# A two-layer graph attention kernel: the second graph's x turned by DMA from fp16 halves instead of by TensorE

## The chip, the cores and the metric

The kernel runs on one core of a Trainium2 chip. The metric is the device time of one execution in microseconds (us), median of the runs. The engines are named as in the profile: PE is TensorE (matrix products), PEld its weight loads, DVE is VectorE, ACT is ScalarE, POOL is GpSimd, SP is SyncE, which here only issues DMAs (SPq is its queue).

## What is computed

Eight graphs of 1024 nodes with 256 features go through two attention layers (k = 0, 1). The reference, cut to its core:

```python
for k in range(L):
    q = jnp.einsum('bnd,fd->bnf', x, Wq[k]) + bq[k]
    kk = jnp.einsum('bnd,fd->bnf', x, Wk[k]) + bk[k]
    scores = jnp.einsum('bof,bif->boi', q, kk) / SCALE
    scores = jnp.where(mask, -1e10, scores)        # mask = rel_edges == 0
    attn = jnp.where(mask, 0.0, softmax(scores, axis=2))
    ctx = jnp.einsum('boi,bid->bod', attn, x)
    ctx = jnp.einsum('bnd,ed->bne', ctx, Wc[k])
    x = layer_norm(x + ctx, ln_g[k], ln_b[k])
```

## The kernel before

Every fp32 operand of a product is scaled by a power of two and split into two fp16 halves, a high and a low one, and a product is three fp16 products (high high, high low, low high). The context and the output weights are folded: z = x Wc is made first, and ctx is attn times z.

**Stages and steps.** The graphs go in pairs (p = 0 to 3). A stage is one layer of one graph, so a pair has four: stage 0 is the first graph's first layer, stage 1 the second graph's first layer, stages 2 and 3 the second layers. A stage has eight steps, one for each tile of 128 rows; step g = 8 s + t. The first eight steps (`FIRST`) come once; then `BODY` (steps 8 to 39) runs once per pair and holds the next pair's stage 0 as its last eight steps. Every engine has its own program, written by a function `step`, and they meet at semaphores. The order is written out by hand; nothing is scheduled by a planner.

**One step g.** PE makes the scores of tile g into `scores_ps` (6 products, from L1187), then the projection groups that the table lists for this step (`FIRST_SCHEDULE` for the first eight steps, `SCHEDULE` after them), then the context product of tile g - 3 (24 products, L1229 to L1231). DVE adds the penalty and takes the row maximum (`masked_scores`, L965, called "the mask of tile g" below), then makes the low halves of the probabilities of tile g - 1 (L981), then the low halves of the step's projections (L825 and L837), then `y` and the statistics of tile g - 4, then penalties (L331) that turn adjacency rows into additive masks. ACT takes what PE projected (high halves, L695 to L708), then `exp_bias` (L750) and the exponential (L753) of tile g, then the high halves of tile g (L773). POOL makes some early penalties and the layer norm (L630 to L644). SP loads adjacency rows and x, and turns the halves of each probability tile through the DMA's crossbar (L471, `DMA_TRANSPOSE landing<-halves`).

**Buffers that couple the engines.** There is one `scores_ps`, one `masked_scores` and one `probs_ps`. PE's scores of tile g + 1 wait for the mask of tile g. The mask of tile g + 1 waits for the exponential of tile g. The exponential of tile g waits for the low halves of tile g - 1, which DVE makes behind the mask of tile g.

**x transposed.** The projections need x transposed, in `xT`, as halves, in four chunks of two tiles. It is made in one of two ways. (a) Groups `("xT", j, s)`: PE transposes the fp32 rows (L1132, 8 of them for two chunks), ACT takes the high halves out of PSUM (L703) and DVE the low ones (L837, `xT<-proj_ps`). (b) `halve_x`: ACT makes the high halves of the untransposed rows (L731), DVE the low ones (L941, `x_halves<-nodes`), and SP turns both with one DMA (`turn_x`, L481), into `xT`. ACT's part stands in step g - 1 right behind the exponential, DVE's at the head of step g ahead of the mask of tile g, SP's in step g ahead of the turn of tile g - 1. `x_halves` has two buffers, so ACT's part for a chunk waits for the landing of the chunk two before. Way (a) is used for the first two graphs (the first one ahead of the steps, the second one in steps 3 and 4), way (b) for every later stage, by the tables `HALVED`.

**x scale.** Both ways need the power of two `x_up` of the graph. For the second graph it comes out of the group `("peak", 1, 0)` in step 1 (L814 to L898). The scale of the second layers (`layer_scale`) is made by DVE at the end of step 5, and POOL's products of it (L581 on) stand ahead of its first layer norm.

Of the kernel before, what the change touches and what calls it, by code (L numbers as in the profile page):

```python
# [28 lines left out]
def gnn_kernel(nc, x, adj, wq, bq, wk, bk, wc, ln_g, ln_b, out):  # L29
# [11 lines left out]
    L, F, _ = wq.shape  # L41
    TILES = N // P
# [4 lines left out]
    STAGES = 2 * L  # L47
# [13 lines left out]

    HALVED = ({0: 0, 1: 1, 3: 2, 4: 3}, {0: 0, 1: 1, 3: 2, 5: 3})

    AHEAD = [("wqk", 0), ("xT", 0), ("xT", 1), ("xT", 2), ("xT", 3), ("q", 0), ("k", 0), ("k", 1), ("q", 1)]
    BEHIND = [("reach", 0), ("wc", 0)]
    FIRST_SCHEDULE = [[], [("z", 0, 0), ("z", 1, 0), ("peak", 1, 0)],
# [3 lines left out]


    PEAKS = {4: ("peak", 0, 0), 6: ("peak", 1, 0)}
    FIRST_Q = AHEAD.index(("q", 0))
    FIRST_GROUPS = len(AHEAD + BEHIND)

# [30 lines left out]
    with ctx:  # L106
        def sb(name, shape, dt=fp32):
            return ctx.enter_context(nc.sbuf_tensor(name, shape, dt))
# [4 lines left out]
        def sem(name):  # L113
            return ctx.enter_context(nc.semaphore(name))

        def split(name, shape):
            return sb(name + "_high", shape, fp16), sb(name + "_low", shape, fp16)
# [21 lines left out]
        xT = sb("xT", [P, TILES, 2, DT, P], fp16)  # L139
        x_halves = [sb(f"x_halves{r}", [P, 2, 2, D], fp16) for r in range(2)]  # L140
        q = [split(f"q{s}", [P, N]) for s in range(2)]
        k = [split(f"k{s}", [P, N]) for s in range(2)]
        z = [sb(f"z{s}", [P, TILES, 2, D], fp16) for s in range(2)]
# [75 lines left out]
        xT_landed = [sem(f"xT_landed{j}") for j in range(TILES // 2)]  # L219
# [133 lines left out]
        def stage_groups(last, s):  # L353
            return [group for t in range(TILES) for group in scheduled(last, s, t)]

        def groups_ahead(last, s):
            return FIRST_GROUPS + sum(len(stage_groups(last, r)) for r in range(s))

        def groups_of(last, g):
            s, t = g // TILES, g % TILES  # L360
            made = stage_groups(last, s)
            first = [(kind, j, 0, len(AHEAD) + i) for i, (kind, j) in enumerate(BEHIND)] if g == 0 else []
            return first + [(kind, j, on, groups_ahead(last, s) + made.index((kind, j, on)))
# [10 lines left out]
        def highs_with(p, last, s, n):  # L374
            first = [(kind, j, 0) for kind, j in AHEAD + BEHIND]
            kinds = [kind for kind, _, _ in first + [group for r in range(STAGES + 1)
                                                     for group in stage_groups(last, r)]]
            return p * (PAIR_GROUPS - 2) + sum(kind not in SPREAD for kind in kinds[:n + 1])
# [9 lines left out]

        AHEAD_GROUPS = [(kind, j, 0, i) for i, (kind, j) in enumerate(AHEAD)]

        def split_with(last, kind, j, s):

            if s == 0 and (kind, j) in AHEAD + BEHIND:
                return (AHEAD + BEHIND).index((kind, j)) + 1
            made_in = s if (kind, j, s) in stage_groups(last, s) else s - 1
            return groups_ahead(last, made_in) + stage_groups(last, made_in).index((kind, j, s)) + 1


        def halved_in(last, g):
            s, t = g // TILES, g % TILES  # L400
            if s == 0 or last and s + 1 >= STAGES:
                return []
            chunk = HALVED[(s + 1) // 2 % L].get(t)
            return [] if chunk is None else [(chunk, s + 1)]

        def step_behind(p, g):
            return (p, g + 1) if g + 1 < STEPS + TILES else (p + 1, TILES)

        def halved_behind(p, g):

            q, h = step_behind(p, g)
            return [(q, j, of) for j, of in halved_in(q == PAIRS - 1, h)] if q < PAIRS else []


        def halved(p, s, j):
            return TILES // 2 * (STAGES * p + s - 2) + j


        def xT_read(p, last, s, j):
# [248 lines left out]
        def _(act):  # L668
# [65 lines left out]
            def step(p, last, g):  # L734
# [23 lines left out]
                for of_p, j, of in halved_behind(p, g):  # L758
                    halve_x(of_p, of, j)
# [33 lines left out]
        def _(dve):  # L793
# [151 lines left out]
            def step(p, last, g):  # L945
                s, t = g // TILES, g % TILES
                u, v = g - LAG - 1, g - 2
                for j, of in halved_in(last, g):
                    halve_x(p, of, j)
# [137 lines left out]
        def _(pe):  # L1087
# [11 lines left out]
            def projection(p, last, kind, j, s, n):  # L1099
# [3 lines left out]
                if kind in ("q", "k", "z"):  # L1103
                    chunks = [j] if kind == "z" else [2 * j, 2 * j + 1]
                    for c in chunks:
                        if p == 0 and s < 2:
                            free = max(free, split_with(last, "xT", c, s))
                        else:
                            pe.wait_ge(xT_landed[c], 16 * (STAGES * p + s - 1))
                if s == 0 and kind in ("q", "z"):  # L1110

                    free = max(free, split_with(last, "wqk" if kind == "q" else "wc", 0, 0))
# [21 lines left out]
                elif kind == "z":  # L1134
                    high_low_w = wcT[layer]
                    for a in range(2):
                        c = 2 * j + a
# [151 lines left out]
```

## Time and profile before

| | us |
|---|---|
| median of 3 runs | 707.39 (704.95 to 707.4) |
| the profiled execution | 706.49 |
| its span, first to last instruction | 704.7 |
| PE busy | 688.6 (98%) |
| DVE busy | 632.1 (90%) |
| ACT busy | 510.1 (72%) |
| POOL busy | 478.1 (68%) |
| the DMA queue of the hardware, share of 16 engines | 83.6% |

The span is what the trace shows, and 1.8 us lie outside it. A busy share is an average over the whole; the stretch that the change touches is some 50 us long. Matmuls overlap in the records, so PE's busy time is its presence and not its peak. PE's products stand at 0.11 us from start to start for 256 columns and 0.22 us for 512.

### The profile page before, as it was taken

To read this page: it belongs to the slowest core of one execution; us is meant where nothing else is said; L and a number is where in the kernel's file an instruction comes from. 1 tells how busy PE (TensorE), PEld (TensorE's weight loads), DVE (VectorE), ACT (ScalarE), POOL (GpSimd) and SP (SyncE) were. 2 spreads that over 40 slices of the span, in tenths; PEclk is the share of its full clock that TensorE was granted. 3 is DMA by queue.
4 is the path that set the end of the run, shared out by engine and by line. 5 is a ranking of instruction groups with operands and counts; after the bars stand their busy time and mean duration, and the time that the engine had idled before them with its cause. 6 is when DMAs were issued, how large, how long until landed. Compare 5 with 4: busy or idle time off the path is not lost.

```text
span 704.7 us, 14761 instructions
## 1 busy us (share of the span) xinstructions
PE 688.6 (98%) x5113; PEld 503.5 (71%) x5113; DVE 632.1 (90%) x1293; ACT 510.1 (72%) x832; POOL 478.1 (68%) x806
## 2 busy tenths in 40 slices
PE   8799999999999999999999999999999999999996
PEld 7476677777677777767777677777767777776775
DVE  5899898999999998999999899899999999888887
ACT  4677688777776788877776878877777677777662
POOL 3646776777766767667667676676766666767676
PEclk9999999999999999999999999999999999999999
DMA  8696689789999889899999997998999986566464
GB/s 326 217 219 135 146 218 235 172 179 204 225 204 225 186 184 229 172 211 190 221 212 194 205 204 193 229 174 179 221 206 205 205 191 134 120 138 133 106 150 120
DMA packets 351298, 134.15 MB, mean 190 GB/s; under 512 B 325492, under 2 KB 342904, under 8 KB 351224
## 3 DMA queue, kind: packets, MB, share of 16 engines
q1 hardware_dynamic: 349936, 131.63, 83.6%
q10 hardware_dynamic: 1128, 1.05, 0.4%
q8 instruction: 41, 0.67, 0.4%
q0 software_dynamic: 160, 0.52, 0.2%
q14 instruction: 33, 0.27, 0.1%
HBM read 43.52 MB, written 8.39 MB: 74 GB/s over the span
## 4 chain that ended last, share of the span: by engine, by line
PE 88%; DVE 5%; issue 3%; POOL 2%; ACT 2%; POOLq 0%; DVEq 0%; ACTq 0%
PE proj_ps L1091 22%; PE ctx_ps L1231 14%; PE ctx_ps L1230 14%; PE ctx_ps L1229 14%; PE scores_ps L1187 7%; PE scores_ps L1188 7%; PE scores_ps L1190 7%; DVE masked_scores L965 1%; PE ctx_ps L1091 1%; DVE halves L981 1%; POOL nodes L644 1%; ACT probs_ps L753 1%; PE scores_ps L1237 0%; POOL centred L641 0%; POOL normed L638 0%
## 5 line engine op out<-in xcount | busy, mean ns | idle before, releaser
L1229 PE MATMUL ctx_ps<-z,landing 128*128 128x256 f16 x1024 | 279.3, 273 | 0.2 <-DVE y L1009 0.2
L1230 PE MATMUL ctx_ps<-z,landing 128*128 128x256 f16 x1024 | 279.2, 273 | 0.0
L1231 PE MATMUL ctx_ps<-z,landing 128*128 128x256 f16 x1024 | 279.2, 273 | 0.0
L965 DVE CUSTOM_DVE_ANT_0 masked_scores<-scores_ps,penalty 128x1024 f32<-128x1024 f32 x128 | 155.9, 1218 | 29.6 <-PE scores_ps L1190 27.5
L753 ACT ACTIVATE probs_ps<-masked_scores,exp_bias,minus_scale 128x1024 f32<-128x1024 f32 x127 | 153.5, 1208 | 4.2
L981 DVE SCALAR_TENSOR_TENSOR halves<-probs_ps,halves 128x1024 f16<-128x1024 f32 x127 | 154.8, 1219 | 0.0
L773 ACT ACTIVATE halves<-probs_ps 128x1024 f16<-128x1024 f32 x127 | 128.7, 1013 | 2.2
L630 POOL TENSOR_TENSOR var_eps<-moments,eps 128x1 f32<-128x1 f32 x124 | 28.2, 227 | 149.5 <-DVE moments L1032 149.5
L1229 PEld LDWEIGHTS ctx_ps<-z,landing 128*128 128x128 f16 x1024 | 100.0, 98 | 19.0 <-DVE y L1009 0.7
L1230 PEld LDWEIGHTS ctx_ps<-z,landing 128*128 128x128 f16 x1024 | 100.0, 98 | 18.2
L1231 PEld LDWEIGHTS ctx_ps<-z,landing 128*128 128x128 f16 x1024 | 100.0, 98 | 11.8
L1187 PE MATMUL scores_ps<-k_high,q_high 128*128 128x512 f16 x256 | 97.2, 380 | 2.7 <-DVE neg_max L965 2.3
L644 POOL TENSOR_TENSOR nodes<-centred,shift 128x256 f32<-128x256 f32 x124 | 90.9, 733 | 9.7
L1188 PE MATMUL scores_ps<-k_low,q_high 128*128 128x512 f16 x256 | 97.1, 379 | 0.0
L641 POOL TENSOR_TENSOR centred<-normed,gain 128x256 f32<-128x256 f32 x124 | 90.3, 728 | 9.7
L750 ACT ACTIVATE exp_bias<-neg_max,exp_scale 128x1 f32<-128x1 f32 x128 | 37.7, 295 | 77.0 <-DVE halves L981 62.7
L1091 PE MATMUL proj_ps<-wcT_high,xT 128*128 128x256 f16 x488 | 90.1, 274 | 0.0
L633 POOL TENSOR_TENSOR rstd<-var_eps,minus_half 128x1 f32<-128x1 f32 x124 | 77.8, 628 | 9.7
L638 POOL TENSOR_TENSOR normed<-centred,rstd 128x256 f32<-128x256 f32 x124 | 76.6, 618 | 9.8
L635 POOL TENSOR_TENSOR centred<-y,moments 128x256 f32<-128x256 f32 x124 | 82.9, 669 | 0.0
L695 ACT ACTIVATE proj_ps<-proj_ps,b_up 128x512 f32<-128x512 f32 x62 | 41.0, 661 | 48.6 <-PE proj_ps L1091 48.4
L1190 PE MATMUL scores_ps<-k_high,q_low 128*128 128x512 f16 x256 | 76.2, 379 | 0.0
(137 smaller groups left out, 1034.7 us busy)
## 6 DMA issues: line engine op xcount, KB each, us to landing
adj_in<-in_adj SPq DMA_DIRECT2D x56, 512.0 KB, 4.6
nodes<-in_x SPq DMA_DIRECT2D x32, 256.0 KB, 3.4
out<-nodes SPq DMA_DIRECT2D x31, 256.0 KB, 2.8
nodes<-in_adj SPq DMA_DIRECT2D x8, 512.0 KB, 8.3
landing<-halves SPq DMA_TRANSPOSE x127, 3.8
xT<-x_halves SPq DMA_TRANSPOSE x56, 3.9
landing<-in_L_gnn_Wc ACTq DMA_DIRECT2D x2, 256.0 KB, 8.4
landing<-in_L_gnn_Wq ACTq DMA_DIRECT2D x2, 128.0 KB, 5.8
```

Source lines behind the costliest of these rows:

```text
L644: nc.gpsimd.tensor_tensor(nodes[node_set(p, s)][:, t, :], centred[:, :], shift[:, layer, :], ALU.add).then_inc(nodes_made, 1)
L753: nc.scalar.activation(late_probs if late else probs_ps[:, :], masked_scores[:, :], ACT.Exp, bias=exp_bias[:, r:r + 1], scale=minus_scale[ ...
L773: nc.scalar.activation(halves16[g % HALVES][:, 0, :], probs_ps[:, :], ACT.Identity, scale=UP).then_inc(highs16_made, 1)
L965: nc.vector.tensor_tensor_reduce(out=masked_scores[:, :], in0=scores_ps[:, :], in1=penalty[s % 2][:, t, :], scale=-1.0 / SCALE, scalar=3e3 ...
L981: nc.vector.scalar_tensor_tensor(out=halves16[r][:, 1, :], in0=probs_ps[:, :], scalar=UP, in1=halves16[r][:, 0, :], op0=ALU.mult, op1=ALU. ...
L1091: last = nc.tensor.matmul(ps, a, b, start=i == 0, stop=i == len(terms) - 1)
L1187: nc.tensor.matmul(ps, qh[:, rows], kh[:, cols], start=True, stop=False)
L1188: nc.tensor.matmul(ps, qh[:, rows], kl[:, cols], start=False, stop=False)
L1190: done = nc.tensor.matmul(ps, ql[:, rows], kh[:, cols], start=False, stop=True)
L1229: nc.tensor.matmul(ps, high, zz[:, i, 0, :], start=i == 0, stop=False)
L1230: nc.tensor.matmul(ps, high, zz[:, i, 1, :], start=False, stop=False)
L1231: done = nc.tensor.matmul(ps, low, zz[:, i, 0, :], start=False, stop=i == TILES - 1)
```

## The change

```diff
+    HALVED_FIRST = {2: 0, 3: 1, 4: 2, 5: 3}
     FIRST_SCHEDULE = [[], [("z", 0, 0), ("z", 1, 0), ("peak", 1, 0)],
                       [("z", 2, 0), ("z", 3, 0), ("wqk", 1, 0), ("wc", 1, 0)],
-                      [("xT", 0, 1), ("xT", 1, 1)], [("xT", 2, 1), ("xT", 3, 1)], [("z", 0, 1), ("z", 1, 1)],
-                      [("q", 0, 1), ("k", 0, 1)], [("k", 1, 1)]]
+                      [], [("z", 0, 1)], [("z", 1, 1), ("q", 0, 1)], [("k", 0, 1)], [("k", 1, 1)]]
...
         def halved_in(last, g):
             s, t = g // TILES, g % TILES
-            if s == 0 or last and s + 1 >= STAGES:
+            if last and s + 1 >= STAGES:
                 return []
-            chunk = HALVED[(s + 1) // 2 % L].get(t)
+            chunk = (HALVED_FIRST if s == 0 else HALVED[(s + 1) // 2 % L]).get(t)
...
         def halved_behind(p, g):
 
+            if p == 0 and g + 1 < TILES:
+                return [(0, j, of) for j, of in halved_in(False, g + 1)]
...
         def halved(p, s, j):
-            return TILES // 2 * (STAGES * p + s - 2) + j
+            return TILES // 2 * (STAGES * p + s - 1) + j
...
-                        if p == 0 and s < 2:
+                        if p == 0 and s == 0:
                             free = max(free, split_with(last, "xT", c, s))
                         else:
-                            pe.wait_ge(xT_landed[c], 16 * (STAGES * p + s - 1))
+                            pe.wait_ge(xT_landed[c], 16 * (STAGES * p + s))
```

The second graph's x now goes way (b): DVE's `halve_x` of chunks 0 to 3 stands at the head of steps 2 to 5, ACT's in steps 1 to 4, SP's `turn_x` in steps 2 to 5. PE's 16 transposes, ACT's 4 high halves out of PSUM and DVE's 4 low ones go. The second graph's groups stood in steps 5 (z, z), 6 (q, k) and 7 (k); now they stand in steps 4 (z), 5 (z, q), 6 (k) and 7 (k). Nothing behind step 7 moves, but for the counts in the waits. In the changed file every line behind the new waits' place stands two further down (L965 is L967, L941 is L943, L731 is L733).

DVE, steps 3 and 4: from the penalty behind step 2's work to the mask of tile 4. `xT<-proj_ps` are the low halves of way (a), `x_halves<-nodes` those of way (b). Before:

```order
L331 TENSOR_SCALAR penalty<-nodes 128x1024 [waits adj_arrived5]
L965 ISA masked_scores,neg_max<-scores_ps,penalty 128x1024 [waits scores_made,probs_made,penalties]
L965 ISA neg_max 128x1
L981 SCALAR_TENSOR_TENSOR halves_2<-probs_ps,halves_2 128x1024 [waits highs16_made]
L837 SCALAR_TENSOR_TENSOR xT<-proj_ps,x_up,xT 128x2x256 [waits scale_step,proj_high] x2
L994 RECIPROCAL inverse<-row_sum 128x2 [waits probs_made]
L998 TENSOR_SCALAR has_edge<-neg_max,z_down 128x2 [waits z_scaled]
L1017 TENSOR_TENSOR weight<-inverse,has_edge 128x2 [waits inverted]
L331 TENSOR_SCALAR penalty<-nodes 128x1024 [waits adj_arrived7]
L965 ISA masked_scores,neg_max<-scores_ps,penalty 128x1024 [waits scores_made,probs_made,early_penalties]
```

and now:

```order
L331 TENSOR_SCALAR penalty<-nodes 128x1024 [waits adj_arrived5]
L943 SCALAR_TENSOR_TENSOR x_halves<-nodes,x_up,x_halves 128x2x256 [waits scale_step,x_highs_made]
L967 ISA masked_scores,neg_max<-scores_ps,penalty 128x1024 [waits scores_made,probs_made,penalties]
L967 ISA neg_max 128x1
L983 SCALAR_TENSOR_TENSOR halves_2<-probs_ps,halves_2 128x1024 [waits highs16_made]
L996 RECIPROCAL inverse<-row_sum 128x2 [waits probs_made]
L1000 TENSOR_SCALAR has_edge<-neg_max,z_down 128x2 [waits z_scaled]
L1019 TENSOR_TENSOR weight<-inverse,has_edge 128x2 [waits inverted]
L331 TENSOR_SCALAR penalty<-nodes 128x1024 [waits adj_arrived7]
L943 SCALAR_TENSOR_TENSOR x_halves<-nodes,x_up,x_halves 128x2x256 [waits scale_step,x_highs_made]
L967 ISA masked_scores,neg_max<-scores_ps,penalty 128x1024 [waits scores_made,probs_made,early_penalties]
```

The pair of low halves out of PSUM behind the mask of tile 3 is gone; one low half from `nodes` stands ahead of each mask, and it waits for ACT (`x_highs_made`).

ACT, steps 2 and 3: from the bias of tile 2 on. Before:

```order
L750 ACTIVATE exp_bias<-neg_max,exp_scale 128x1 [waits qk_scaled,lows16_made,masked]
L753 ACTIVATE probs_ps,row_sum<-masked_scores,exp_bias,minus_scale 128x1024 [waits bias_ready]
L773 ACTIVATE halves_2<-probs_ps 128x1024 [waits probs_made]
L703 ACTIVATE xT<-proj_ps,x_up 128x2x256 [waits scale_step,proj_made] x2
L750 ACTIVATE exp_bias<-neg_max,exp_scale 128x1 [waits qk_scaled,lows16_made,masked]
```

and now:

```order
L752 ACTIVATE exp_bias<-neg_max,exp_scale 128x1 [waits qk_scaled,lows16_made,masked]
L755 ACTIVATE probs_ps,row_sum<-masked_scores,exp_bias,minus_scale 128x1024 [waits bias_ready]
L733 ACTIVATE x_halves<-nodes,x_up 128x2x256 [waits scale_step,x_in11]
L775 ACTIVATE halves_2<-probs_ps 128x1024 [waits probs_made]
L752 ACTIVATE exp_bias<-neg_max,exp_scale 128x1 [waits qk_scaled,lows16_made,masked]
L755 ACTIVATE probs_ps,row_sum<-masked_scores,exp_bias,minus_scale 128x1024 [waits bias_ready]
L733 ACTIVATE x_halves<-nodes,x_up 128x2x256 [waits xT_landed0,scale_step,x_in12]
```

A high half stands between each exponential and the high halves of the same tile; the first two chunks' have only x and its scale to wait for, the third also the landing of chunk 0.

PE, step 4: the end of the scores of tile 4, what is projected in that step, and (before) the first product of the context. Before:

```order
L1190 MATMUL scores_ps<-k_high,q_low 128x512 x2
L1132 MATMUL proj_ps<-ident,nodes 128x128 [waits x_in12,proj_split]
L1132 MATMUL proj_ps<-ident,nodes 128x128 x3
L1132 MATMUL proj_ps<-ident,nodes 128x128 [waits x_in13,proj_split]
L1132 MATMUL proj_ps<-ident,nodes 128x128 x3
L1229 MATMUL ctx_ps<-z,landing 128x256 [waits transposed1]
```

and now:

```order
L1192 MATMUL scores_ps<-k_high,q_low 128x512 x2
L1093 MATMUL proj_ps<-wcT_high,xT 128x256 [waits proj_split,xT_landed0]
L1093 MATMUL proj_ps<-wcT_low,xT 128x256
L1093 MATMUL proj_ps<-wcT_high,xT 128x256 x2
L1093 MATMUL proj_ps<-wcT_low,xT 128x256
L1093 MATMUL proj_ps<-wcT_high,xT 128x256 x2
L1093 MATMUL proj_ps<-wcT_low,xT 128x256
L1093 MATMUL proj_ps<-wcT_high,xT 128x256 x2
L1093 MATMUL proj_ps<-wcT_low,xT 128x256
L1093 MATMUL proj_ps<-wcT_high,xT 128x256
L1231 MATMUL ctx_ps<-z,landing 128x256 [waits transposed1]
```

The eight transposes are gone, and the z group of chunk 0 (12 products), which waits for the DMA that turned the chunk, stands in their place.

## Rows read from the trace of the kernel before

**Rows 1.** Who waited for whom on PE, whole span: us in total, times, longest.

```profile
PE scores_ps L1187 <- DVE neg_max L965: 2.3, 3, 0.9
PE proj_ps L1132 <- DVE wqk_low L837: 0.8, 1, 0.8
```

**Rows 2.** Two stretches: length, busy PE, PEld, DVE, ACT, POOL, granted clock, DMA share, GB/s.

```profile
34.84:75.67 40.83, 39.14 (x294) 28.39 (x292) 40.52 (x77) 28.62 (x46) 24.45 (x38) 1.00 0.73 163
80.00:680.00 600.00, 600.00 (x4487) 438.04 (x4486) 543.95 (x1109) 452.40 (x736) 415.49 (x715) 1.00 0.88 190
```

**Rows 3.** DVE in time: start, duration, line, operation. Masks of tiles 2 to 9.

```profile
35.44 1.22 DVE L965 CUSTOM_DVE_ANT_0 masked_scores<-scores_ps,penalty 128x1024 f32<-128x1024 f32 x1
...
41.68 1.21 DVE L965 CUSTOM_DVE_ANT_0 masked_scores<-scores_ps,penalty 128x1024 f32<-128x1024 f32 x1
...
46.27 1.22 DVE L965 CUSTOM_DVE_ANT_0 masked_scores<-scores_ps,penalty 128x1024 f32<-128x1024 f32 x1
...
51.40 1.19 DVE L965 CUSTOM_DVE_ANT_0 masked_scores<-scores_ps,penalty 128x1024 f32<-128x1024 f32 x1
...
58.15 1.23 DVE L965 CUSTOM_DVE_ANT_0 masked_scores<-scores_ps,penalty 128x1024 f32<-128x1024 f32 x1
...
64.31 1.18 DVE L965 CUSTOM_DVE_ANT_0 masked_scores<-scores_ps,penalty 128x1024 f32<-128x1024 f32 x1
...
71.83 1.21 DVE L965 CUSTOM_DVE_ANT_0 masked_scores<-scores_ps,penalty 128x1024 f32<-128x1024 f32 x1
...
77.97 1.21 DVE L965 CUSTOM_DVE_ANT_0 masked_scores<-scores_ps,penalty 128x1024 f32<-128x1024 f32 x1
```

**Rows 4.** DVE in time, what stands between those masks and bears on the change.

```profile
34.71 0.15 DVE L896 TENSOR_SCALAR x_up<-exponent 128x1 int32<-128x1 int32 x1
...
40.23 1.53 DVE L331 TENSOR_SCALAR penalty<-nodes 128x1024 bf16<-128x1024 int32 x1
...
43.96 1.40 DVE L837 SCALAR_TENSOR_TENSOR xT<-proj_ps,x_up,xT 128x512 f16<-128x512 f32 x2
...
61.03 0.68 DVE L825 TENSOR_TENSOR k_low<-proj_ps,k_high 128x512 f16<-128x512 f32 x1
...
70.79 1.12 DVE L941 SCALAR_TENSOR_TENSOR x_halves<-nodes,x_up,x_halves 128x512 f16<-128x512 f32 x1
```

**Rows 5.** A later step with way (b), DVE: from mask to mask.

```profile
82.20 1.23 DVE L965 CUSTOM_DVE_ANT_0 masked_scores<-scores_ps,penalty 128x1024 f32<-128x1024 f32 x1
...
86.96 0.75 DVE L941 SCALAR_TENSOR_TENSOR x_halves<-nodes,x_up,x_halves 128x512 f16<-128x512 f32 x1 [0.72 <-ACT x_halves L731]
87.62 1.22 DVE L965 CUSTOM_DVE_ANT_0 masked_scores<-scores_ps,penalty 128x1024 f32<-128x1024 f32 x1
```

**Rows 6.** The same step, ACT: the high half of x.

```profile
86.22 0.70 ACT L731 ACTIVATE x_halves<-nodes,x_up 128x512 f16<-128x512 f32 x1
```

**Rows 7.** POOL in time: two penalties, first product of the second scale, nodes of tile 3.

```profile
36.58 7.22 POOL L331 TENSOR_SCALAR penalty<-adj_in 128x1024 bf16<-128x1024 int32 x2
58.30 0.19 POOL L581 TENSOR_TENSOR qk_up<-x_up,w_qk_up 128x1 f32<-128x1 f32 x1 [14.50 <-DVE x_down L898]
...
75.42 0.72 POOL L644 TENSOR_TENSOR nodes<-centred,shift 128x256 f32<-128x256 f32 x1
```

**Rows 8.** PE in time: step 4 to the scores of tile 5; scores of tile 10.

```profile
43.48 0.38 PE L1187 MATMUL scores_ps<-k_high,q_high 128*128 128x512 f16 x1
...
44.77 1.29 PE L1132 MATMUL proj_ps<-ident,nodes 128*128 128x128 f32 x8
45.90 0.27 PE L1229 MATMUL ctx_ps<-z,landing 128*128 128x256 f16 x1
...
48.52 0.38 PE L1187 MATMUL scores_ps<-k_high,q_high 128*128 128x512 f16 x1
...
79.24 0.39 PE L1187 MATMUL scores_ps<-k_high,q_high 128*128 128x512 f16 x1 [0.74 <-DVE neg_max L965]
```

**Rows 9.** The 56 turns of x (`xT<-x_halves`), whole span: from issue to landing.

```profile
DMA to landing us min/median/max: 2.7/3.9/6.0
```

## Prediction

> **What bounds the kernel now.** I read who waited for PE, then two stretches, then the time order of DVE around the change. Behind 80 us PE is never idle (600.00 busy of 600.00 us), DVE works 543.95 of them [rows 2]. There PE sets the pace, and a delay met before 80 us is carried to the end: the question is only when PE begins the scores of tile 10, at 79.24 before [rows 8]. Ahead of that PE waits: 2.3 us in three places for the row maximum that DVE makes, and 0.83 us at the transposes of x for a projection bank [rows 1]. In the stretch of the change, 34.84 to 75.67, DVE has work for 40.52 of 40.83 us [rows 2]. So two engines are full in the first eight steps, and DVE is the one that PE waits for at the end of them: the scores of tile 10 stand 1.27 us behind the start of the mask of tile 9 [rows 3, 8], with PE idle 0.74 before. The sum is made in starts of the masks, m2 to m9, which were 35.44, 41.68, 46.27, 51.40, 58.15, 64.31, 71.83 and 77.97 [rows 3].
>
> **PE's part.** Eight transposes take 45.90 - 44.77 = 1.13 us [rows 8], sixteen 2.26. They go, and with them the wait of 0.83. The z, q and k groups are as many as before. What PE saves is worth something only where DVE isn't later.
>
> **DVE's part, in work.** Gone are two pairs of low halves out of PSUM, 1.40 a pair [rows 4], about 2.7 in all since neighbours overlap. Added are four low halves of x from SBUF. One costs 87.62 - 86.96 = 0.66 from its start to the mask's [rows 5], and 71.83 - 70.79 = 1.04 in a slower case [rows 3, 4]. Work alone makes the sum 4 x 0.66 - 2.7 = 0 to 4 x 1.04 - 2.7 = +1.5. But work isn't all. The removed halves stood behind the mask, where what they needed was ready; the new ones stand ahead of the mask and wait for ACT's high half, which stands behind the exponential. That closes a ring: mask of tile g, low halves of g - 1, exponential of g, high half of x, low half of x, mask of g + 1. A later step shows its length with nothing else in it: 87.62 - 82.20 = 5.42 us, with DVE idle 0.72 for ACT's high half [rows 5, 6]. Steps 3 and 4 took 4.59 and 5.13 [rows 3].
>
> **Mask by mask.** Chunk 0: the scale ends at 34.86 [rows 4], ACT's half takes 0.70 [rows 6], DVE's starts at 35.66, and m2 is 36.32, +0.88. Step 2 has the same work on DVE as before, so it ends at 41.68 + 0.88 = 42.56, long after ACT's half of chunk 1. The new low half then costs 0.66 or 1.04; POOL runs a penalty there (its two last from 36.58 to 43.80 [rows 7]) and the DVE penalty beside the same POOL work is drawn out to 1.53 [rows 4], so I take the slow price, 1.04: m3 = 43.60, +1.92. Step 3: DVE's own work has shrunk, but the ring holds: m4 = 43.60 + 5.42 = 49.02, +2.75. Step 4, the ring again: m5 = 54.44, +3.04. Chunk 3's high half needs the landing of chunk 1, whose turn is issued from 43.6 on; 6.0 us is the longest landing of 56 [rows 9], against some 53 when it is wanted: hidden. Step 5 has no half of x on DVE's head of step 6 and the same number of low halves (z and q for z and z), 58.15 - 51.40 = 6.75 as before: m6 = 61.19, +3.04. Step 6 loses one low half (k alone for q and k), 0.60 of the 0.68 record [rows 4]: 6.16 - 0.60, m7 = 66.75, +2.44. Step 7 is as it was, 7.52: m8 = 74.27, +2.44. For m9 another route comes last. POOL's layer norms start behind the second layer's scale, which DVE makes at the end of step 5: 58.30 before [rows 7], +3.04 now. POOL works through four tiles without a break until 76.14 [rows 7], and ACT's half of x for the next stage waits for tile 3. That gives m9 = 77.97 + 3.04 = 81.01, while the ring alone would give 80.2. Scores of tile 10: 81.01 + 1.27 = 82.28, **+3.04 us**.
>
> **Is PE in time for these masks?** A step costs it 1.29 for scores (44.77 - 43.48), 2.62 for the context (48.52 - 45.90) [rows 8] and 1.30 for a group. Tile 4's scores start at m3 + 1.28 = 44.88, tile 5's at 50.30 (m4), tile 6's at 56.8 by PE's own work, tile 7's at 62.5 (m6), tile 8's at 68.0 (m7), tile 9's at 75.6 (m8), where PE alone would be ready at 73.2. So PE isn't late for any mask, and its 2.26 us less go into more idle time, about 2.4 us of it ahead of tile 4's scores.
>
> A fall of PE's clock there costs nothing either: the next four steps leave 2.3 us of room ahead of tile 9's scores. The four turns add to SP's queue, each behind two adjacency loads and ahead of a probability turn. Chunks 2 and 3 are wanted by the k group of step 7, at about 63.8; chunk 3 is halved at 54.4. That is 9 us for an issue and a landing of at most 6.0 [rows 9]: hidden, unless the queue is blocked for over 3 us.
>
> **A rule against a row.** The DVE penalty at 40.23 took 1.53 us although a POOL penalty ran from about 40.2 to 43.80 [rows 4, 7]: slowed, not stopped. The Trainium skill ("SBUF — State Buffer", section "SBUF: two separate sides") says that the port pair shared by VectorE and GpSimd is an exclusive lock, that an operation with two SBUF inputs takes it, and that "the other fully blocks". By that rule the half of chunk 1 would begin only when POOL's penalty is over; the trace here speaks against it for the penalty, and has no such half beside a POOL penalty.
>
> **The rivals.** (1) The forecast, ring and POOL route: +3.04, with bounds of +2.2 (0.66 for chunk 1, and POOL less disturbed by DVE) and +3.9; **59%**. (2) The other side: PE's work sets the end after all, because DVE's order has room that I don't see. Then the 2.26 us of transposes and up to 0.83 of wait come off: 706.5 - 2.3 = 704.2. It decides if the masks of tiles 3 to 5 are less than 1 us later than before. Against it: DVE's 40.52 of 40.83 [rows 2]. **6%**. (3) Only DVE's work counts, since ACT's halves come early: 0.9 for chunk 0 and 0 to 0.4 for the rest, +0.3 to +1.3, 707.2; against it stands the 0.72 of waiting in rows 5. **15%**. (4) Chunk 1's half waits for the end of POOL's penalty at 43.80 and is done at 44.46: m3 0.86 later than I have it, +3.9, 710.4. This is what the lock of that section would do here. **7%**. (5) SP's queue blocks: turns of x and of probabilities land over 3 us late, the k group of step 7 or the context waits, m8 goes with it, +4 to +5, 711. For it: the DMA share rises with four turns more in a stretch that holds 0.73 already [rows 2]. **13%**. That the change doesn't do what it says is excluded by the order of instructions: the four halves and turns stand where the tables put them.
>
> **The numbers.** The profiled execution took 706.49 us (span 704.7). With +3.04 it is 709.5. The median of the three runs, 707.39, lies 0.9 above it and would give 710.4; the lowest is 704.95. I take 709.7. The range holds cases 1, 3, 4 and most of 5, and reaches half a microsecond further for the scatter of the runs: 706.8 to 712.0. About 0.5% (3.5 us) is what a measurement of this kernel can tell from no change. The forecast lies inside that by a little: some 13 of case 1's 59, most of case 4 and most of case 5 lie above it, 29 in all. Faster by over 0.5% would need case 2 with all of its 3.1 us and a lucky median: 3. The rest, 68, is within 0.5%.
>
> **What would show each step.** DVE: m2 near 36.3 and m3 near 43.6; steps 3 and 4 from mask to mask 5.4 us each, with a wait of DVE for `x_halves` of ACT at chunks 2 and 3 (1.6 and 0.4). If these waits are missing, case 3 is right. POOL's first product of the second scale near 61.3, m9 near 81.0, PE's scores of tile 10 near 82.3, and no PE idle behind that. PE: 16 transposes fewer, a wait for `neg_max` of over 2 us ahead of tile 4's scores. PE waiting for the turns of x would be case 5; the half of chunk 1 over 1.2 us long, case 4. The prediction is wrong if the scores of tile 10 start before 80.5 or after 83.5, or if PE has new idle time behind 85.

## The result, and the profile after

The changed kernel takes 708.41 us (median of 14 runs, 706.99 to 709.6) against 706.41 us of the kernel before (14 runs, 704.92 to 708.61): a ratio of 1.0027, 95% interval 1.0018 to 1.0036. It is slower by 1.9 us, within the half per cent. The forecast was 709.7 us, with a difference of +3.04; the sign and the mechanism held, the difference was too large by half (the trace of the kernel after shows +2.10 where the forecast had 3.04).

VectorE (DVE) in time, kernel after, answering to [rows 3, 4]: start, duration, line, operation, and in brackets how long DVE was idle ahead of it and for whom.

```profile
35.62 0.75 DVE L943 SCALAR_TENSOR_TENSOR x_halves<-nodes,x_up,x_halves 128x512 f16<-128x512 f32 x1 [0.19 <-ACT x_halves L733]
36.28 1.22 DVE L967 CUSTOM_DVE_ANT_0 masked_scores<-scores_ps,penalty 128x1024 f32<-128x1024 f32 x1
...
41.07 1.06 DVE L331 TENSOR_SCALAR penalty<-nodes 128x1024 bf16<-128x1024 int32 x1
42.05 0.74 DVE L943 SCALAR_TENSOR_TENSOR x_halves<-nodes,x_up,x_halves 128x512 f16<-128x512 f32 x1
42.71 1.21 DVE L967 CUSTOM_DVE_ANT_0 masked_scores<-scores_ps,penalty 128x1024 f32<-128x1024 f32 x1
...
47.46 0.75 DVE L943 SCALAR_TENSOR_TENSOR x_halves<-nodes,x_up,x_halves 128x512 f16<-128x512 f32 x1 [1.40 <-ACT x_halves L733]
48.13 1.22 DVE L967 CUSTOM_DVE_ANT_0 masked_scores<-scores_ps,penalty 128x1024 f32<-128x1024 f32 x1
...
52.88 0.75 DVE L943 SCALAR_TENSOR_TENSOR x_halves<-nodes,x_up,x_halves 128x512 f16<-128x512 f32 x1 [0.26 <-ACT x_halves L733]
53.55 1.22 DVE L967 CUSTOM_DVE_ANT_0 masked_scores<-scores_ps,penalty 128x1024 f32<-128x1024 f32 x1
...
64.08 2.21 DVE L331 TENSOR_SCALAR penalty<-nodes 128x1024 bf16<-128x1024 int32 x2
...
78.95 1.12 DVE L943 SCALAR_TENSOR_TENSOR x_halves<-nodes,x_up,x_halves 128x512 f16<-128x512 f32 x1 [1.09 <-ACT x_halves L733]
79.99 1.21 DVE L967 CUSTOM_DVE_ANT_0 masked_scores<-scores_ps,penalty 128x1024 f32<-128x1024 f32 x1
```

The new halves stand ahead of the masks of tiles 2 to 5, and DVE waits for ScalarE's part before three of the four, longest (1.40 us) at chunk 2. Steps 3 and 4 are 48.13 - 42.71 = 5.42 and 53.55 - 48.13 = 5.42 us from mask to mask, where they were 4.59 and 5.13 [rows 3].

The same stretch of the kernel after as [rows 2] showed of before, same columns:

```profile
34.84:75.67 40.83, 35.62 (x262) 24.83 (x260) 38.75 (x72) 26.67 (x43) 22.97 (x35) 1.00 0.89 182
```

TensorE (PE) is busy 35.62 us in place of 39.14, and DVE 38.75 in place of 40.52: both wait more than before. Who waited on PE, whole span (us in total, times, longest), beside [rows 1]:

```profile
PE scores_ps L1189 <- DVE neg_max L967: 4.3, 5, 1.4
...
PE scores_ps L1189 <- DVE k_low L827: 1.4, 2, 1.1
...
PE ctx_ps L1231 <- DVE z L839: 0.9, 1, 0.9
...
PE ctx_ps L1231 <- DMA landing<-halves: 0.3, 1, 0.3
```

Waits for the row maximum rose from 2.3 to 4.3 us, and those for the low halves of `k` from 0.4 us in one place to 1.4 in two. The wait for the low halves of `z` is new, and so is one for a turned probability tile. The PE work saved, 2.26 us, went into waiting. The longest wait for a row maximum is ahead of the scores of tile 4:

```profile
44.08 0.38 PE L1189 MATMUL scores_ps<-k_high,q_high 128*128 128x512 f16 x1 [1.39 <-DVE neg_max L967]
```

GpSimd (POOL) gets the second layers' scale at 60.49 in place of 58.30 [rows 7]:

```profile
60.49 0.19 POOL L583 TENSOR_TENSOR qk_up<-x_up,w_qk_up 128x1 f32<-128x1 f32 x1 [16.31 <-DVE x_down L900]
```

### The profile page after: what moved, and what is told of

Its sections match the earlier page's. It is cut to its first block, busy times and chain, and to the rows that moved or that the text cites. A ratio compares the mean times of both kernels' runs of the same rounds, so it can differ in the third digit from the quotient of the medians.

```text
span 706.7 us, 14741 instructions
## 1 busy us (share of the span) xinstructions
PE 686.4 (97%) x5097; PEld 501.4 (71%) x5097; DVE 632.6 (90%) x1293; ACT 509.7 (72%) x832; POOL 480.8 (68%) x806
## 3 DMA queue, kind: packets, MB, share of 16 engines
q10 hardware_dynamic: 1128, 1.05, 0.5%
## 4 chain that ended last, share of the span: by engine, by line
PE 87%; DVE 5%; issue 3%; POOL 2%; ACT 2%; POOLq 0%; ACTq 0%; DVEq 0%
PE proj_ps L1093 22%; PE ctx_ps L1233 14%; PE ctx_ps L1231 14%; PE ctx_ps L1232 14%; PE scores_ps L1189 7%; PE scores_ps L1192 7%; PE scores_ps L1190 7%; DVE masked_scores L967 2%; DVE halves L983 1%; PE ctx_ps L1093 1%; POOL nodes L646 1%; PE scores_ps L1239 0%; POOL centred L643 0%; POOL normed L640 0%; ACT x_halves L733 0%
## 5 line engine op out<-in xcount | busy, mean ns | idle before, releaser
L967 DVE CUSTOM_DVE_ANT_0 masked_scores<-scores_ps,penalty 128x1024 f32<-128x1024 f32 x128 | 156.0, 1219 | 29.2 <-PE scores_ps L1192 26.9
L635 POOL TENSOR_TENSOR rstd<-var_eps,minus_half 128x1 f32<-128x1 f32 x124 | 79.8, 643 | 9.7
L1093 PE MATMUL proj_ps<-xT,wqk_high 128*128 128x512 f16 x248 | 73.8, 379 | 0.6 <-DVE xT L839 0.6
```

The costliest lines, as they stand in the source:

```text
L967: nc.vector.tensor_tensor_reduce(out=masked_scores[:, :], in0=scores_ps[:, :], in1=penalty[s % 2][:, t, :], scale=-1.0 / SCALE, scalar=3e3 ...
L1093: last = nc.tensor.matmul(ps, a, b, start=i == 0, stop=i == len(terms) - 1)
```

## How the runs are compared

Profiled executions differ ahead of the change, as the last section shows: the DVE penalty that stands in front of the mask of tile 2 began anywhere from 33.45 to 36.88 us. So each trace is read from the start of that penalty, P (34.84 before, 34.74 after). "Trace" in the table is the span less P, against 704.7 - 34.84 = 669.86 of before; "timed" is the measured ratio less one, times 706.3 us, with its interval. Then the distances from mask to mask, step 2 (m2 to m3) to step 8 (m8 to m9).

| kernel | trace | timed | P to m2 | 2 | 3 | 4 | 5 | 6 | 7 | 8 |
|---|---|---|---|---|---|---|---|---|---|---|
| before | 0 | 0 | 0.60 | 6.24 | 4.59 | 5.13 | 6.75 | 6.16 | 7.52 | 6.14 |
| after | +2.10 | +1.9 (1.3 to 2.5) | 1.54 | 6.43 | 5.42 | 5.42 | 6.79 | 5.96 | 7.54 | 6.15 |
| `low_behind` | +0.32 | +0.6 (-0.1 to 1.2) | 0.60 | 6.24 | 4.23 | 5.36 | 7.42 | 5.95 | 7.52 | 6.14 |
| `act_ahead` | +1.69 | +0.8 (0.1 to 1.5) | 1.54 | 6.43 | 4.23 | 6.25 | 6.79 | 5.96 | 7.52 | 6.14 |
| `act_behind` | +6.36 | +5.5 (4.5 to 6.5) | 3.25 | 6.84 | 6.47 | 6.47 | 6.78 | 5.97 | 7.53 | 6.15 |
| `pe_kept` | +2.11 | +2.8 (1.8 to 3.7) | 1.54 | 6.43 | 5.41 | 5.42 | 6.85 | 5.94 | 7.53 | 6.13 |
| `groups_back` | +2.31 | +1.8 (1.0 to 2.5) | 1.54 | 6.44 | 5.41 | 5.42 | 6.79 | 6.16 | 7.53 | 6.15 |
| `weights_step3` | +1.91 | +1.7 (1.1 to 2.3) | 1.54 | 6.20 | 5.42 | 5.42 | 6.79 | 5.96 | 7.53 | 6.16 |
| `scale_step3` | -1.36 | -1.7 (-2.3 to -1.1) | 1.54 | 6.43 | 5.52 | 5.42 | 5.20 | 5.03 | 6.05 | 5.42 |
| `before_scale3` | -0.86 | -0.6 (-1.1 to 0.1) | 0.60 | 6.25 | 6.19 | 5.14 | 5.46 | 5.90 | 6.57 | 5.42 |
| `behind_scale3` | -1.94 | -1.9 (-2.6 to -1.2) | 0.60 | 6.24 | 5.54 | 5.08 | 5.85 | 5.19 | 6.42 | 5.42 |
| `pool14_scale3` | -1.16 | -1.6 (-2.2 to -1.0) | 1.54 | 6.43 | 5.58 | 5.42 | 5.20 | 5.04 | 6.05 | 5.43 |

## The experiments

**The ring, opened on VectorE's side (`low_behind`).** DVE's low halves of x go behind the mask and the probability halves of the same step:

```diff
             def step(p, last, g):
-                for j, of in halved_in(last, g):
-                    halve_x(p, of, j)
+                if s > 0:
+                    for j, of in halved_in(last, g):
+                        halve_x(p, of, j)
...
+                if s == 0:
+                    for j, of in halved_in(last, g):
+                        halve_x(p, of, j)
                 if p == 0 and g == 1:
                     graph_peak(1)
```

> The changed kernel, with VectorE's low halves of x of steps 2 to 5 behind the mask and the probability halves of the step in place of ahead of the mask. Theory: the work is the same, the ring is open, so only the added work of about 0.6 us is left: mask of tile 3 near 42.0, tile 4 near 46.2, tile 5 near 51.3, tile 6 near 58.8; the end 1.5 us earlier than in the changed kernel, near 706.9. Rival (later landings of x delay the z, q and k groups, since each turn is issued later): TensorE waits for x in steps 4 to 7 and the time is 708.4 or more.

Measured 706.7 us, ratio 1.0008 (0.9998 to 1.0017). Step 3 is 4.23 us in place of 5.42, DVE reaches m2 at once, and the work of the last half turns up in step 5 (7.42). The rest, +0.3 us, is what is left when the work of way (b) replaces that of way (a). So the place ahead of the mask, and not the halves, the DMAs or the tables, makes 1.8 of the 2.1 us of the trace (1.3 of the 1.9 as timed). The 0.3 holds some luck: step 2 got one half more (0.66 us) and kept its 6.24 us, since DVE's penalty ahead of m3 now met less of POOL's and took 0.82 us in place of 1.53 [rows 4]:

```profile
41.82 0.82 DVE L331 TENSOR_SCALAR penalty<-nodes 128x1024 bf16<-128x1024 int32 x1
```

**Opened on ScalarE's side (`act_ahead`).** ScalarE makes the high halves of chunks 1 to 3 ahead of bias and exponential:

```diff
                 if p > 0 or g > 0:
                     projections(p, groups_of(last, g))
+                if p == 0 and 2 <= g < 5:
+                    for of_p, j, of in halved_behind(p, g):
+                        halve_x(of_p, of, j)
```

(and not again behind the exponential).

> The changed kernel, with ScalarE's high halves of chunks 1 to 3 moved ahead of the bias and the exponential of steps 2, 3 and 4 (chunk 0 stays behind the exponential). Theory (the ring mask, low halves, exponential, high half of x, low half of x, next mask sets steps 3 and 4): VectorE no longer waits 1.40 and 0.26 us for x_halves; the mask of tile 4 comes near 46.9 us in place of 48.13, of tile 5 near 52.0 in place of 53.55, the scores of tile 10 and the end 1.5 us earlier than in the changed kernel, near 706.9 us. Rival (TensorE or the landings of the turned x set the stretch): the masks of tiles 4 and 5 stay where they are, and the time stays at 708.4.

Measured 707.02 us, ratio 1.0011 (1.0001 to 1.0021). Step 3 falls to 4.23 us as expected: the ring is gone there. Step 4 didn't, it rose to 6.25. ScalarE in `act_ahead`, same columns as above:

```profile
49.49 0.72 ACT L733 ACTIVATE x_halves<-nodes,x_up 128x512 f16<-128x512 f32 x1 [2.43 <-DMA xT<-x_halves]
...
50.44 1.21 ACT L758 ACTIVATE probs_ps<-masked_scores,exp_bias,minus_scale 128x1024 f32<-128x1024 f32 x1
```

Chunk 3's half may only begin when chunk 1 has landed, since `x_halves` has two buffers, and now the exponential of tile 4 stood behind that wait of 2.43 us. A landing that had been hidden became a new link, and the trace gains 0.4 us and not the 1.5 expected. The timed 707.02 us is close to the 706.9 expected all the same, but not for the reason given. The timed gain against the changed kernel (1.1 us) is larger than the trace's; whether the landing came earlier in other executions was not looked at.

**The ring, made longer (`act_behind`).** ScalarE's halves of x one place later, behind the 0.92 us of the probabilities' high halves:

```diff
+                if p == 0 and 1 <= g < 5:
+                    for of_p, j, of in halved_behind(p, g):
+                        halve_x(of_p, of, j)
                 for graph, j in peaks_in(p, last, g):
                     chunk_peak(graph, j)
```

(and no longer right behind the exponential).

> The changed kernel, with ScalarE's high halves of x of steps 1 to 4 one place later: behind the high halves of the probabilities (0.92 us) in place of right behind the exponential. Theory (ring): 0.9 us more for chunk 0, none for chunk 1 (VectorE comes to it late), 0.9 each for chunks 2 and 3: steps 3 and 4 take 6.3 us each from mask to mask in place of 5.4, and the end is 2.7 us later, 711.1. Rival (the ring has room): 708.4.

Measured 712.38 us, ratio 1.0078 (1.0064 to 1.0092): +4 us against the changed kernel, more than the 2.7 expected. Steps 3 and 4 went from 5.42 to 6.47 each, 1.05 for the 0.92 that were put in. At chunk 0 m2 came 1.71 later, not 0.9, and step 2, where nothing was expected, grew by 0.41. DVE in `act_behind`:

```profile
36.10 1.60 DVE L947 SCALAR_TENSOR_TENSOR x_halves<-nodes,x_up,x_halves 128x512 f16<-128x512 f32 x1 [1.04 <-ACT x_halves L733]
37.63 1.21 DVE L971 CUSTOM_DVE_ANT_0 masked_scores<-scores_ps,penalty 128x1024 f32<-128x1024 f32 x1
...
42.42 1.47 DVE L331 TENSOR_SCALAR penalty<-nodes 128x1024 bf16<-128x1024 int32 x1
```

and POOL in `act_behind`:

```profile
36.12 7.23 POOL L331 TENSOR_SCALAR penalty<-adj_in 128x1024 bf16<-128x1024 int32 x2
```

The half waited 0.85 us longer and then met the beginning of a POOL penalty, which drew it out from 0.75 to 1.60. The 0.41 of step 2 are DVE's penalty, 1.47 us for 1.06: it ran into the end of POOL's second one (43.35).

**TensorE's saving (`pe_kept`).** The 16 transposes kept as idle work in the changed kernel:

```diff
                 elif kind == "z":
+                    if p == 0 and s == 1 and j < 2:
+                        for a in range(4):
+                            for d in range(DT):
+                                nc.tensor.transpose(bank_as(n, kind)[:, a % 2, d * P:(d + 1) * P],
+                                                    nodes[s][:, 4 * j + a, d * P:(d + 1) * P], ident[:, :])
```

> The changed kernel, with the 16 transposes of x on TensorE kept as idle work: 8 ahead of the products of the first z group in step 4 and 8 ahead of the second in step 5, into the bank that those products overwrite. Theory (TensorE has room ahead of the scores of tiles 7 to 9): the masks of tiles 3 to 9 stay within 0.1 us, and the time stays at 708.4. Rival (TensorE's work sets the stretch, and its saving was what kept the loss small): 2.26 us more, 710.7.

Measured 708.63 us, ratio 1.0039 (1.0026 to 1.0052): 0.2 us above the changed kernel by the medians and 0.8 by the ratios, whose intervals overlap (five runs). From P to m9 and to the end the trace is the changed kernel's within 0.01 us, and steps 2 to 8 within 0.06. By the trace the work that the change takes off PE is worth nothing there; the rival's 2.3 us more is excluded by the runs too.

**The tables alone (`groups_back`).** The changed kernel with the groups in their old steps:

```diff
-                      [], [("z", 0, 1)], [("z", 1, 1), ("q", 0, 1)], [("k", 0, 1)], [("k", 1, 1)]]
+                      [], [], [("z", 0, 1), ("z", 1, 1)], [("q", 0, 1), ("k", 0, 1)], [("k", 1, 1)]]
```

> The changed kernel, with the second graph's groups back in their old steps: z and z in step 5, q and k in step 6, k in step 7. Theory (the halves of x ahead of the mask cost the time, the spread of the groups is worth little): masks of tiles 4 to 6 as in the changed kernel, tile 7 later by the 0.6 us of one more low half, the end 0 to 0.6 us later, 708.4 to 709.0. Rival (the groups in step 4, which wait for a landing, are what delays the stretch): 1 us or more earlier, 707.4 or less.

Measured 708.43 us, ratio 1.0025 (1.0014 to 1.0036): as the changed kernel. Step 6 gets 0.2 us back (0.6 was expected), no other step moves. The spread of z, q and k is neither cause nor cure.

**Filling the wait of step 3 (`weights_step3`).** The second layer's weight groups from step 2 into step 3:

```diff
-                      [("z", 2, 0), ("z", 3, 0), ("wqk", 1, 0), ("wc", 1, 0)],
-                      [], [("z", 0, 1)], [("z", 1, 1), ("q", 0, 1)], [("k", 0, 1)], [("k", 1, 1)]]
+                      [("z", 2, 0), ("z", 3, 0)],
+                      [("wqk", 1, 0), ("wc", 1, 0)], [("z", 0, 1)], [("z", 1, 1), ("q", 0, 1)], [("k", 0, 1)], [("k", 1, 1)]]
...
-                    sp.wait_ge(proj_made, WIDE)
+                    sp.wait_ge(proj_made, WIDE + 2)
```

> The changed kernel, with the second layer's two weight groups (8 transposes, two high and two low halves) in step 3 in place of step 2, where VectorE now waits 1.40 us. Theory (VectorE's work of step 2 plus the wait of step 3 set the mask of tile 4): the mask of tile 3 comes 1.3 us earlier, step 3 stays at 5.4 us since the work fits into the wait, and the end is 1.3 us earlier, 707.1. Rival (the delay is set by the landings or by TensorE): 708.4.

Measured 708.07 us, ratio 1.0024 (1.0015 to 1.0033). A miss: the 1.3 us fit into step 3 as expected (5.42), but step 2 fell by 0.23, not by 1.3. DVE in `weights_step3`:

```profile
40.75 1.37 DVE L331 TENSOR_SCALAR penalty<-nodes 128x1024 bf16<-128x1024 int32 x1
42.04 1.51 DVE L943 SCALAR_TENSOR_TENSOR x_halves<-nodes,x_up,x_halves 128x512 f16<-128x512 f32 x1
43.47 1.21 DVE L967 CUSTOM_DVE_ANT_0 masked_scores<-scores_ps,penalty 128x1024 f32<-128x1024 f32 x1
```

With less work ahead of them, DVE's penalty and half of x moved into the passage from one POOL penalty to the next and took 1.37 and 1.51 us in place of 1.06 and 0.74. The ring of step 2 (5.42) would have allowed only 1.0 anyhow, which I had overlooked.

**The second scale in step 3 (`scale_step3`).**

```diff
-                if p == 0 and g == 5:
+                if p == 0 and g == 3:
                     layer_scale()
```

> The changed kernel, with VectorE's seven instructions of the second layers' scale at the end of step 3 (where VectorE waits 1.40 us for ScalarE) in place of the end of step 5. Theory (VectorE's work and waits add up until the mask of tile 9, and GpSimd's norms follow that scale): the wait swallows 1.4 of the 1.6 us, the mask of tile 6 comes near 58.9 in place of 60.34, GpSimd starts its norms 12 us earlier, and the end is 1.4 to 1.7 us earlier, near 706.9. Rival (the ring alone sets the masks up to tile 9, whatever VectorE does between): no change, 708.4.

Measured 704.58 us, ratio 0.9976 (0.9967 to 0.9985): 3.6 us better than the changed kernel by the ratios, twice what was expected, and 1.7 better than the kernel before. Step 3 grows by 0.10 and step 5 shrinks by 1.59, so the wait swallowed 1.5 us as the theory said. But steps 6, 7 and 8 also shrink, by 0.93, 1.49 and 0.73; in all m9 is 4.64 us earlier from P, of which 3.46 reached the end. DVE in `scale_step3`:

```profile
63.61 1.32 DVE L331 TENSOR_SCALAR penalty<-nodes 128x1024 bf16<-128x1024 int32 x2
...
69.07 1.27 DVE L331 TENSOR_SCALAR penalty<-nodes 128x1024 bf16<-128x1024 int32 x2
70.36 0.72 DVE L943 SCALAR_TENSOR_TENSOR x_halves<-nodes,x_up,x_halves 128x512 f16<-128x512 f32 x1
```

and POOL in `scale_step3`:

```profile
48.80 0.62 POOL L583 TENSOR_TENSOR qk_up<-x_up,w_qk_up 128x1 f32<-128x1 f32 x1 [3.56 <-DVE x_down L900]
...
53.95 0.19 POOL L632 TENSOR_TENSOR var_eps<-moments,eps 128x1 f32<-128x1 f32 x1 [3.48 <-DVE moments L1034]
```

The two penalties of step 6 took 2.21 us in the changed kernel (above) and take 1.32 here; the half of x ahead of m8 cost 1.12 before [rows 4] and costs 0.72. With the scale late, POOL idles 16 us and then runs four layer norms without a break, beside DVE's penalties of steps 6 and 7, and both slow down (POOL's products of 0.61 and 0.73 us take up to 0.94 and 1.05 there). With the scale early, each norm is done when its moments come. DVE is then no longer what PE waits for last. PE's last idle time ahead of 130 us in `scale_step3`, at 60.5 us, is for a turned probability tile (us in total, times, longest):

```profile
PE ctx_ps L1231 <- DMA landing<-halves: 0.7, 1, 0.7
```

**The same edit on the kernel before (`before_scale3`).**

> The kernel before (x turned by TensorE), with the second layers' scale at the end of step 3 in place of step 5. VectorE has no wait there to swallow it. Theory (a late scale makes GpSimd run four norms in one burst beside VectorE's penalties of steps 6 and 7, which slows both, and the norm of tile 3 is waited for): step 3 is 1.6 us longer, step 5 1.6 us shorter, steps 6 to 8 together 2 to 3 us shorter; TensorE can give back only the 1.6 us that it idled ahead of the scores of tiles 9 and 10, so 704.8 us, as fast as the changed kernel with the same edit (704.6). Rival (that edit helped only because it filled the wait that the change had made): no gain here, 706.3.

Measured 705.61 us, ratio 0.9992 (0.9984 to 1.0001): between the 704.8 expected and the rival's 706.3, with an interval that just reaches no change. The trace shows 0.86 us gained. The burst is gone here too: steps 6 to 8 are 17.89 us in place of 19.82. Step 3 grows by the full 1.60, as nothing swallows it. Who waited on PE from 33 to 130 us:

```profile
PE scores_ps L1187 <- DVE neg_max L965: 0.5, 1, 0.5
PE proj_ps L1132 <- DVE wqk_low L837: 0.5, 1, 0.5
PE proj_ps L1091 <- DVE xT L837: 0.3, 1, 0.3
```

PE hardly waits any more, and not at all behind 51 us, so it is the limit: from P to m9 DVE gained 1.60 us, of which 0.86 reached the end. Against it, the changed kernel with the same edit is faster: 0.9976 against 0.9992, with intervals that still touch (up to 0.9985, from 0.9984), 0.5 us by the traces and 1.1 by the ratios. The traces' waits agree with PE's work as the reason: from P to 130 us PE waits 2.9 us in `scale_step3` and 1.3 here, so of the 2.26 us of transposes taken off PE some 0.6 are left. The direct test, the transposes kept in `scale_step3`, was not run, so this is argued and not shown.

**Two tries on top.** `behind_scale3` has both edits, `low_behind` and `scale_step3`; `pool14_scale3` has the early scale and one more early penalty on POOL:

```diff
-    EARLY_BY_POOL = 2 * TILES - 4
+    EARLY_BY_POOL = 2 * TILES - 2
```

> The changed kernel with two edits together: VectorE's low halves of x of steps 2 to 5 behind the mask, and the second layers' scale at the end of step 3. Theory (VectorE's sum of work up to the mask of tile 6 is the limit there, TensorE behind it): the mask of tile 2 comes 0.85 us earlier, step 3 stays at 5.5 us (its work), step 5 has 0.6 more, so 0.3 to 0.5 us earlier in all than the changed kernel with the scale alone: near 704.2, ahead of both kernels. Rival (the edits' gains add up: 1.4 for the halves behind the mask, 3.6 for the scale): 703.1.

> The changed kernel with the second layers' scale at the end of step 3 and one more early penalty (row tile 4 of the second graph) on GpSimd in place of VectorE's step 6. GpSimd idles there from 44 to 49 us. Theory (TensorE sets the pace from step 6 on, so VectorE's 0.6 us less is worth nothing, and 3.6 us of GpSimd beside steps 3 and 4 slow VectorE's penalty or half of x by up to 0.8 us each): 704.5 to 705.5, no better than the scale alone (704.6). Rival (VectorE's work still sets the pace up to tile 9): 0.6 us earlier, 704.0.

Measured 704.3 us, ratio 0.9973 (0.9963 to 0.9983), and 705.01 us, 0.9978 (0.9969 to 0.9986). `behind_scale3` is 0.6 us better than `scale_step3` by the trace and the same within the intervals by the runs; that the gains don't add up is shown (their sum would be 703.1). What opening the ring gave, PE lost in part to the landing of the same probability tile, 1.30 us for the 0.68 of `scale_step3`; behind it PE has no idle time up to 130 us. In `behind_scale3`:

```profile
PE ctx_ps L1235 <- DMA landing<-halves: 1.3, 1, 1.3
```

`pool14_scale3` gives nothing, as expected: step 6 takes 5.04 us with or without the penalty, as DVE now waits there for PE's scores. In `pool14_scale3`:

```profile
63.81 1.23 DVE L967 CUSTOM_DVE_ANT_0 masked_scores<-scores_ps,penalty 128x1024 f32<-128x1024 f32 x1 [0.54 <-PE scores_ps L1192]
```

The three kernels with the early scale on top of the change beat both kernels of this study; which of them is the fastest is not settled by the runs.

## Why the prediction was right, and where its size was off

The time foretold, 709.7 us, was 1.3 above the measured 708.41. Some 1.1 of it is the difference (3.04 for 1.9), and 0.2 is the base, which had been taken a little above the profiled execution's 706.49.

- **PE's saving is worth nothing: right.** `pe_kept` puts the work back at no cost in the trace.
- **Chunk 0, +0.88: right.** From P to m2 it is 1.54 for 0.60, +0.94.
- **Step 2, a further +1.04: the term that was mis-sized.** It was +0.19 (6.43 for 6.24). I took 1.04 us for the half of chunk 1 as it ran beside POOL work; it took 0.66 from its start to the mask's (42.71 - 42.05). And I kept the DVE penalty ahead of it at its old length; it fell from 1.45 to 0.98 us of DVE's time (41.07 to 42.05), since it came later against POOL's penalty. Together 0.85 us. The bound of 0.66 for the half was given; that a delay can move the neighbours out of a collision, too, was not thought of. Which way this goes depends on where the delay lands them: in `act_behind` it moved the same penalty into one.
- **Steps 3 and 4, the ring of 5.42: right** to 0.01 us, with the waits of DVE where they were foretold (1.40 for 1.6, and 0.26 for 0.4).
- **Step 5, 6.75: right (6.79). Step 6, 5.56: 0.40 too short,** since its penalties met more of POOL's burst, 2.21 us for the 1.81 (62.48 to 64.29) of before. **Step 7, 7.52: right.**
- **POOL's route to m9: right in kind.** The wait for `x_halves` ahead of m9 is there, 1.09 us as before (1.07), and m9 is later by 2.12 from P, as POOL's first product is (2.29). The forecast of 3.04 less 0.85 is 2.19. The route also held more than I read in it: it slows DVE on its way, which the scale runs showed.
- **PE in time for all masks: nearly.** The wait ahead of tile 4's scores was 1.39 us and not over 2, as m3 was early. One context product waited 0.33 us for its landing, which I had hidden; no mask of DVE waited for scores behind it, so it cost nothing. And PE's wait of 1.1 us for `k_low` at tile 8's scores came from DVE. The signs named ahead hold: the scores of tile 10 started at 81.27 (82.28 foretold, 80.5 to 83.5 allowed), and behind 85 us PE waits 1.2 us in two places, as before.
- **The rivals.** That PE's work sets the stretch (2) fell by `pe_kept`. That only work counts (3) fell by the ring's two steps; `low_behind` is that case, built, at +0.3. The port lock (4) fell: the half of chunk 1 ran its usual 0.74 us in the middle of POOL's penalty, so it wasn't stopped until that ended (what POOL does stop is in the last section). SP's queue (5) fell for the change itself: nothing on the path waited for x to land, though one of the four turns landed after 6.9 us where 6.0 had been taken as the longest. In `act_ahead` and the kernels with the early scale a landing did come onto the path.

## What to carry to other kernels

A piece of work taken off the busiest engine saves nothing in a stretch where another engine's chain sets the pace; write down that chain first, and see at which point of it the replacement stands. Put a hand-over between two engines where the waiting engine has other work first: the same exchange cost 2.1 us with the halves ahead of the mask and 0.3 with them behind it. And look at an engine that idles long and then works without a break: what releases it late (here seven tiny instructions) also makes it collide with its neighbour (two penalties of DVE took 2.21 us beside it, and 1.32 without).

## What was not expected

**The clock at the start.** Three executions from 28 to 32 us: length, busy PE, PEld, DVE, ACT, POOL, granted clock, DMA share, GB/s. First `act_ahead`:

```profile
28.00:32.00 4.00, 3.19 (x27) 2.57 (x28) 3.96 (x8) 3.17 (x8) 1.87 (x1) 1.00 0.42 133
```

the kernel before:

```profile
28.00:32.00 4.00, 3.73 (x20) 2.71 (x21) 3.56 (x7) 2.27 (x6) 1.69 (x1) 0.57 0.40 133
```

and `scale_step3`:

```profile
28.00:32.00 4.00, 3.65 (x18) 2.60 (x19) 3.57 (x7) 2.35 (x6) 1.77 (x1) 0.50 0.41 133
```

All kernels are alike up to there, and PE had idled 3.57 us from 24.7 to 28.3. In `act_ahead` the granted clock stayed at 2.4 GHz (1.00), in the others it was at 1.2 GHz for most of the 4 us (0.57) or all of it (0.50), and P was 33.45, 34.84 and 35.80. That is as much as the whole effect of the change, and it is the likely cause of most of the 2 to 3 us of scatter between runs of one kernel. The runs agree: the changed kernel took 709.5 to 709.6 us in the three with a mean granted clock of 0.994, 708.2 to 708.8 in the eight at 0.995 to 0.997, and 707.0 to 707.1 in the three at 0.998. Only the profiled ones show where in the kernel the clock was low. (The latest P, the 36.88 of `behind_scale3`, has another part: that execution was 1 us late before the clock fell.) It is why single traces must be compared from a point behind it.

**When a POOL penalty disturbs DVE.** A POOL penalty lasts 3.63 us. It drew out what DVE did at its beginning and, for DVE's penalties, at its end, and not a half of x in between. At the beginning, `pool14_scale3` (POOL, then DVE) and `low_behind` (the same):

```profile
46.65 3.63 POOL L331 TENSOR_SCALAR penalty<-nodes 128x1024 bf16<-128x1024 int32 x1 [2.62 <-DMA nodes<-in_adj]
...
47.42 0.80 DVE L943 SCALAR_TENSOR_TENSOR x_halves<-nodes,x_up,x_halves 128x512 f16<-128x512 f32 x1
```

```profile
37.46 7.22 POOL L331 TENSOR_SCALAR penalty<-adj_in 128x1024 bf16<-128x1024 int32 x2
...
38.65 0.74 DVE L943 SCALAR_TENSOR_TENSOR x_halves<-nodes,x_up,x_halves 128x512 f16<-128x512 f32 x1
```

A half of x that began 0.77 us behind POOL's start took 0.80, hardly more than its 0.74; one that began 1.19 behind it was not drawn out at all. Those that met the very beginning ended 1.6 us behind it (`act_behind` 36.10 to 37.70, POOL's from 36.12; a DVE penalty in the kernel before 40.23 to 41.76, POOL's from about 40.17). With 0.68 to 0.74 us of their own that is a stop of about 0.9 us and then the ordinary pace. At the end, DVE's penalties of 0.68 us took 1.47 in `act_behind` (42.42 to 43.89, POOL's until 43.35) and 1.37 in `weights_step3` (40.75 to 42.12, POOL's first until about 41.57): both ended 0.55 us behind POOL's end. No half of x met an end, so whether one would be stopped there is not shown.

The Trainium skill ("SBUF — State Buffer", section "SBUF: two separate sides") has the loser blocked for the whole instruction. These runs agree with a block, but of the first 0.9 us, and of DVE's penalties in the last one too; a half of x in between ran freely. Why there are two such times, for instance one in which POOL reads and one in which it writes, isn't shown.
